# Experts' second weight parts on VectorE alone, first parts of the activations and the weighted bias on ScalarE, token rows after the last substitution

## The edit

The second parts of fc2 go from GpSimd to VectorE, which then makes those of both matrices. ScalarE makes the first part of the hidden activations after the gelu, and writes each expert's bias times the slots' weights into the row buffer; VectorE's work on a finished row becomes one instruction, product times weight plus that row. In the list of steps the logits of batches 0 to 2 and the count go ahead of the last `pv`, the token rows of all batches go behind the last logits, and the first weight parts come earlier. The buffers of weight parts are also allocated in another order.

```diff
-             [[("otr", 1, 1)], [("route", 0)]] + p2[:3] + [[("oT", 1, 1)], [("count",)], [("ytok", 0), ("xtok", 0)]] + p2[3:6] + out(1)[1:] + p2[6:]
+             [[("otr", 1, 1)]] + p2[:3] + [[("oT", 1, 1)]] + p2[3:6] + out(1)[1:] + p2[6:]
...
-             [[("otr", 1, 2)], [("route", 1)]] + p3[:3] + [[("oT", 1, 2)], [("ytok", 1), ("xtok", 1)]] + p3[3:6] + out(2)[1:] + p3[6:]
-             + [[("route", 2)], [("ytok", 2), ("xtok", 2)]]]
+             [[("otr", 1, 2)]] + p3[:3] + [[("oT", 1, 2)]] + p3[3:6] + out(2)[1:] + p3[6:]]
...
+        else:
+            o += [("route", i) for i in range(B - 1) if b == B - 1] + [("count",)] * (b == B - 1)
         o += [("pv", 1, b)]
...
-    o += [("otr", 1, B - 1)] + sum(out(B - 1), [])
-
-    o += [("wfirst", 0, 0), ("route", B - 1), ("ytok", B - 1), ("xtok", B - 1), ("choice", 0), ("choice", 1), ("rank", 0), ("rank", 1)]
-    o += [("wfirst", 0, 1), ("onehot", 0), ("slots", 0), ("gather", 0), ("wsplit", 0, 0), ("weights",), ("gates", 0), ("wsplit", 0, 1)]
-    o += [("wfirst", 1, 0), ("dispT", 0), ("up", 0, 0), ("onehot", 1), ("onehot", 2), ("slots", 1), ("gather", 1), ("slots", 2), ("gather", 2)]
-    o += [("hsplit", 0, 0), ("up", 0, 1), ("wsplit", 1, 0), ("dispT", 1), ("onehot", 3), ("wfirst", 1, 1), ("wsplit", 1, 1), ("slots", 3)]
+    last = sum(out(B - 1), [])
+    o += [("wfirst", 0, 0), ("otr", 1, B - 1), ("wsplit", 0, 0), last[0], ("wfirst", 0, 1)] + last[1:]
+    o += [("wfirst", 1, 0), ("wsplit", 0, 1), ("route", B - 1)] + [("ytok", i) for i in range(B)] + [("xtok", i) for i in range(B)]
+    o += [("wfirst", 1, 1), ("choice", 0), ("choice", 1), ("rank", 0), ("rank", 1), ("onehot", 0), ("slots", 0), ("gather", 0)]
+    o += [("wsplit", 1, 0), ("weights",), ("dispT", 0), ("gates", 0), ("up", 0, 0), ("onehot", 1), ("onehot", 2), ("slots", 1), ("gather", 1)]
+    o += [("slots", 2), ("gather", 2), ("hsplit", 0, 0), ("up", 0, 1), ("wsplit", 1, 1), ("dispT", 1), ("onehot", 3), ("slots", 3)]
...
+                    act.wait_ge(h_whole, 2 * e + half + 1)
+                    if e >= 2:
+                        wait_pe(act, ("down", e - 2, 1))
+                    ms = slice(half * (MT // 2), (half + 1) * (MT // 2))
+                    A(h_parts[e % 2][0][:, ms, :], out, ACT.Copy).then_inc(h_first, 1)
+                    if half:
...
+                        for s in range(2):
+                            A(eo[e % 2][:, s, :], b2b[:, e, :], ACT.Copy, scale=slot_gate[:, 2 * e + s:2 * e + s + 1]
+                              ).then_inc(bias_ready, 1)
...
-                elif kind == "wsplit" and step[2] == 0:
+                elif kind == "wsplit":
...
-                    link(V.tensor_copy(first, hidden))
                     give_back(up, V.tensor_tensor(second, hidden, first[:].bitcast(F32), ALU.subtract))
...
-                    give_back(step, V.tensor_tensor(row, big(slot, 2)[:, 0:D], b2b[:, e, :], ALU.add))
-                    after_give_back(step)
-                    V.tensor_scalar(row, row, slot_gate[:, 2 * e + s:2 * e + s + 1], None, ALU.mult).then_inc(eo_ready, 1)
+                    ins = V.scalar_tensor_tensor(out=row, in0=big(slot, 2)[:, 0:D], scalar=slot_gate[:, 2 * e + s:2 * e + s + 1],
+                                                 in1=row, op0=ALU.mult, op1=ALU.add)
+                    give_back(step, ins)
...
-                elif kind == "wsplit" and step[2] == 1:
-                    _, e, i = step
-                    pool.wait_ge(w_second[1], e)
-                    pool.wait_ge(w_first, NUMBER[step] + 1)
-                    first, second = w_parts[1][e % 2]
-                    G_.tensor_tensor(second[:], fcw[e % NW][1], first[:].bitcast(F32), ALU.subtract).then_inc(w_second[1], 1)
```

More of the change, by code:

```diff
@@ L546, in parts_of @@
                      for which in ("first", "second")] for i in range(2)]
-        w_parts = [parts_of("fc1", CT, HID), parts_of("fc2", MT, D)]
+        fc1_parts = parts_of("fc1", CT, HID)
+        d_parts = parts_of("input", CT, CAP)
         h_parts = parts_of("hidden", MT, CAP)
-        d_parts = parts_of("input", CT, CAP)
+        w_parts = [fc1_parts, parts_of("fc2", MT, D)]
         rows_order = [s for s in ORDER if s[0] in ("max", "kmax")]
@@ L714, in program @@
         ytok_stored, xtok_stored = sem("token_rows_stored"), sem("residual_rows_stored")
-        eo_ready = sem("expert_rows_ready")
+        gates_ready, bias_ready = sem("first_slot_weights_ready"), sem("weighted_bias_ready")
+        h_first = sem("hidden_first_parts")
         scattered = sem("expert_rows_added")
@@ L851, in _ @@
                     wait_pe(sp, ("probs", 1, b, NGS[1] - 1))
+                    if b == B - 1:
+                        sp.wait_ge(w_loaded[0], 16)
                     for e, i in (((1, 1),), ((0, 0),), ((0, 1), (1, 0)))[b - 1]:
@@ L1462, in _ @@
                             ins.then_inc(h_whole, 1)
+                    act.wait_ge(h_whole, 2 * e + half + 1)
[4 more added lines that the diff above has]
+                    if half:
+                        act.wait_ge(*((gates_ready, 1) if e == 0 else (ids_ready, e + 1)))
+                        if e == 0:
+                            act.wait_ge(b2_loaded, 16)
+                        if e >= 2:
+                            act.wait_ge(scattered, 16 * 2 * (e - 1))
+                        for s in range(2):
+                            A(eo[e % 2][:, s, :], b2b[:, e, :], ACT.Copy, scale=slot_gate[:, 2 * e + s:2 * e + s + 1]
+                              ).then_inc(bias_ready, 1)
                 elif kind == "wfirst" or kind == "wsplit" and step[1] >= 2:
                     _, e, i = step
-                    act.wait_ge(w_loaded[e % NW], 32 * (e // NW + 1))
+                    act.wait_ge(w_loaded[e % NW], 16 if e == 0 and i == 0 else 32 * (e // NW + 1))
                     if e >= 2:
@@ L1926, in _ @@
                         after_give_back(step)
+                        V.nop().then_inc(gates_ready, 1)
                     else:
@@ L1951, in _ @@
                     ms = slice(half * (MT // 2), (half + 1) * (MT // 2))
-                    dve.wait_ge(h_whole, 2 * e + half + 1)
+                    dve.wait_ge(h_first, 2 * e + half + 1)
                     if e >= 2:
@@ L1962, in _ @@
                     slot = filled(step)
[L1963 to L1966, removed]
+                    dve.wait_ge(bias_ready, 2 * e + s + 1)
                     row = eo[e % 2][:, s, :]
                     settle()
-                    give_back(step, V.tensor_tensor(row, big(slot, 2)[:, 0:D], b2b[:, e, :], ALU.add))
-                    after_give_back(step)
-                    V.tensor_scalar(row, row, slot_gate[:, 2 * e + s:2 * e + s + 1], None, ALU.mult).then_inc(eo_ready, 1)
+                    ins = V.scalar_tensor_tensor(out=row, in0=big(slot, 2)[:, 0:D], scalar=slot_gate[:, 2 * e + s:2 * e + s + 1],
+                                                 in1=row, op0=ALU.mult, op1=ALU.add)
+                    give_back(step, ins)
         @block.gpsimd
@@ L2073, in _ @@
                         pool.wait_ge(scattered, 16 * 2 * e)
-                    pool.wait_ge(eo_ready, 2 * e + s + 1)
+                    wait_done(pool, step, "dve")
                     G_.indirect_dma_start(out=d["out"], out_offset=bass.IndirectOffsetOnAxis(
```

## The program it belongs to

```python
# S = 1024 tokens, D = 256, E = 8 experts, HIDDEN = 1024, K = 2, C = K * S // E = 256 slots
u = jax.scipy.linalg.solve_triangular(A, v, lower=True)          # second attention
...
scores = jax.nn.softmax(xt @ wg, axis=-1)
gate_vals, idx = jax.lax.top_k(scores, K)
gate_vals = gate_vals / jnp.clip(jnp.sum(gate_vals, -1, keepdims=True), 1e-09)
...  # place of each token among its expert's C slots; those past C are dropped
disp = disp.at[idx[:, s], pos_safe].add(xt * valid[:, None])
h = gelu(jnp.einsum('ecd,edh->ech', disp, fc1_w) + fc1_b[:, None, :])   # exact gelu
eo = jnp.einsum('ech,ehd->ecd', h, fc2_w) + fc2_b[:, None, :]
y = y + g[:, None] * eo[idx[:, s], pos_safe]
x = x + y
```

## Baseline

| | |
|---|---|
| time, median of 3 | 816.64 us (815.1 to 820.79) |
| profiled execution, its own time | 821.3 us |
| its span in the profile | 819.4 us |
| granted TensorE clock, mean | 0.761 of full speed |
| busy: PE, DVE, ACT, POOL | 526.1, 586.3, 303.6, 249.6 us |
| chain of waits, share of the span | PE 21%, DVE 18%, issue 3%, ACT 3% |
| fc second parts, DVE (L1947) in the chain | 3% |
| fc second parts on POOL (L2056) | 8 of 5.13 us |
| first matmul of an expert | at 687.06 us |

### Profiler output for the unedited kernel

The page is one execution under the profiler, slowest core; times in us unless marked ns, Lnnn a source line. Parts: engine busy times, 40 slices in busy tenths (PEclk is TensorE's granted clock), DMA queues, the critical chain, the costliest instruction groups (busy, mean ns, idle before and its releaser), DMA issues. The chain is left out here.

```text
span 819.4 us, 18218 instructions
## 1 busy us (share of the span) xinstructions
PE 526.1 (64%) x7549; PEld 432.4 (53%) x7549; DVE 586.3 (72%) x1140; ACT 303.6 (37%) x723; POOL 249.6 (30%) x321
## 2 busy tenths in 40 slices
PE   0362665875759544337566576588979644688995
PEld 0252544764648443325444365466657434688995
DVE  6899699797969847766646675664464257999982
ACT  3354333543456330062553203632403241354440
POOL 2000000000000000104848815834840004558783
PEclk9875755986898786755586767696869856899998
DMA  8145041050000100760070050012121503554622
GB/s 309 41 80 116 1 89 28 1 117 1 2 0 2 52 0 20 156 136 4 3 155 6 23 104 8 6 35 70 34 56 39 182 31 128 180 136 135 194 27 26
DMA packets 48211, 56.07 MB, mean 68 GB/s; under 512 B 25136, under 2 KB 42048, under 8 KB 43648
## 3 DMA queue, kind: packets, MB, share of 16 engines
q1 hardware_dynamic: 44784, 49.90, 23.2%
q0 software_dynamic: 3344, 4.99, 3.4%
HBM read 43.15 MB, written 10.49 MB: 65 GB/s over the span
## 5 line engine op out<-in xcount | busy, mean ns | idle before, releaser
L882 PE MATMUL psum<-arena 32*32 32x16 f32 (+23 forms) x5713 | 365.4, 275 | 234.8 <-DVE arena L1589 76.5
L882 PEld LDWEIGHTS psum<-arena 128*32 128x32 f32 (+8 forms) x5713 | 289.9, 129 | 310.0 <-DVE arena L1589 79.2
L2045 POOL TENSOR_TENSOR arena<-arena 128x31 f32<-128x31 f32 (+15 forms) x124 | 68.6, 553 | 9.7
L2043 POOL TENSOR_TENSOR arena<-arena 128x31 f32<-128x31 f32 (+15 forms) x124 | 63.7, 514 | 9.7
L1381 ACT ACTIVATE psum<-psum,arena 128x256 f32<-128x256 f32 (+7 forms) x128 | 45.6, 363 | 31.7 <-DVE arena L1650 31.4
L2024 POOL DMA_DIRECT2D arena<-wq x1 | 0.9, 862 | 172.0 <-PE psum L882 172.0
L2065 POOL DMA_INDIRECT arena<-dispatched,arena x16 | 24.2, 1512 | 87.4 <-DVE arena L1932 83.1
L1559 DVE TENSOR_TENSOR_SCAN arena<-arena 128x255 f32<-128x255 f32 x64 | 42.5, 726 | 11.4 <-ACT arena L1293 11.3
L1660 DVE TENSOR_REDUCE arena<-psum 128x2 f32<-128x512 f32 (+1 forms) x48 | 41.3, 861 | 12.9 <-PE psum L882 12.2
L1350 ACT ACTIVATE arena<-psum 128x512 f32<-128x512 f32 (+1 forms) x48 | 35.3, 736 | 39.1 <-PE psum L882 39.0
L1457 ACT ACTIVATE psum<-psum,arena 128x256 f32<-128x256 f32 x64 | 24.6, 449 | 53.7 <-PE psum L882 53.7
(11 more groups left out here) (187 smaller groups left out, 1004.5 us busy)
## 6 DMA issues: line engine op xcount, KB each, us to landing
arena<-fc SPq DMA_DIRECT2D x16, 1024.0 KB, 5.0
arena<-parts SPq DMA_DIRECT2D x40, 256.0 KB, 4.5
parts<-arena SPq DMA_DIRECT2D x16, 384.0 KB, 3.6
arena<-parts SPq DMA_DIRECT2D x40, 128.0 KB, 5.2
arena<-arena SPq DMA_DIRECT2D x128, 8.0 KB, 1.8
arena<-xT SPq DMA_DIRECT2D x1, 1024.0 KB, 9.3
arena<-w1T SPq DMA_DIRECT2D x1, 1024.0 KB, 10.9
arena<-w2T SPq DMA_DIRECT2D x1, 1024.0 KB, 12.9
```

Of the source, the lines that this page charges most:

```text
L882: return nc.tensor.matmul(out, lhsT, rhs, start=start, stop=stop)
L2043: link(G_.tensor_tensor(tmp, A3[:, k + 1:BLK, k:k + 1].to_broadcast([P, rows, w]), X3[:, k:k + 1, 0:w].to_broadcast([P, rows, w]), ALU.mult))
L2045: ins = G_.tensor_tensor(X3[:, k + 1:BLK, 0:w], X3[:, k + 1:BLK, 0:w], tmp, ALU.add)
```

## On the chip

The edit saved 3.3% of the run time.

| | before | after |
|---|---|---|
| time, median | 818.7 us (815.1 to 821.9, 4 runs) | 791.2 us (790.2 to 793.0, 4 runs) |
| ratio after to before, 95% interval | | 0.967 (0.962 to 0.972) |
| profiled execution, its time and span | 821.3, 819.4 us | 791.8, 789.9 us |
| busy: PE, DVE, ACT, POOL | 526.1, 586.3, 303.6, 249.6 us | 515.3, 555.2, 326.1, 213.7 us |
| last block of the second batch's solution on VectorE | 557.6 us | 552.8 us |

The kernel is 3.3% faster, 27 us by the medians. The median before was 816.6 us when the forecast was made; a fourth run, of 821.9 us, makes it 818.7.

A forecast was written before the change was run, and what follows sets the result against it. VectorE was taken to bound the expert stage, TensorE after the change. Gains of 9, 2, 4 less 2 to 3, 1 and 0.4 us were summed to about 14.5 off 816.6: 802 us, range 793 to 810.

The forecast's parts named there:

- VectorE bounds the expert stage before, TensorE after, at about 12.3 us per expert: Expert loop: VectorE falls from a 15.5 us period to 11.5 us per expert, below TensorE's roughly 12.3, which then bounds.
- Two subtractions on VectorE cost 4.6 us where one beside GpSimd cost 5.91: Expert loop: without GpSimd's subtraction, VectorE's second parts of both matrices cost 4.6 us, less than fc1's 5.91 before.
- Closing the loop's gaps and a risen clock bring 11 us: Expert loop, 700 to 780 us: closing most of 11 us without matmuls brings 9, the rising clock another 2.
- the stalled conversion and the early weight parts bring 4 us, the token rows take 2 to 3 back: Ahead of the first expert: ending the 5.09 us conversion stall and earlier weight parts bring 4 us, token rows cost 2 to 3.
- Steps taken out of the substitutions bring 1 us: Substitution ahead of the experts: having fewer steps among its own saves 1 us.
- The tail is 0.4 us shorter: End of the kernel, behind the expert loop: a shorter tail saves 0.4 us.
- The feared case, ScalarE's queue holding the hidden buffers: Expert loop: copies and bias rows queued behind weight copies make TensorE wait, token rows lie exposed; gain vanishes, end 820 us.

## Afterwards

### Why the prediction was right in direction and wrong in size

The forecast was 802 us, 14.5 less than the 816.6 known then; measured were 791.2 us, 27 less than the 818.7 of all runs. The main cause of the measured outcome is that GpSimd's subtraction of the fc2 weights, up to 5.2 us per expert, held VectorE instructions that work in SBUF alone until it was done, and that VectorE also carried copies that ScalarE had room for. A 2.29 us subtraction of VectorE took 5.91 us beside it and ended 2.16 us after GpSimd's. With all of these engine shares put back and the new order kept, the kernel took 814.4 us; with them as in the change, 791.2: 23 of the 27 us. With GpSimd's subtraction alone put back it took 803.8 us, so this is the larger of the two parts tested singly; with the hidden activations' first parts alone put back, 796.4. In the stages that these two edits touch, their traces were 10.6 and 3.4 us longer.

- *VectorE bounds the expert stage before, TensorE after, at about 12.3 us per expert.* Right. The period was 12.25 to 12.40 us, and TensorE busy 20.00 of 20 us at full clock in three stretches on end. VectorE was busy 49.0 of these 60 us, about 10.0 per expert, where 11.5 had been estimated.
- *Two subtractions on VectorE cost 4.6 us where one beside GpSimd cost 5.91.* Right: all 16 took 2.28 to 2.29 us.
- *Closing the loop's gaps and a risen clock bring 11 us.* This is the step that failed. The term was mis-sized: the loop went from 115.0 to 100.6 us in the first pair of traces, 14.4 less, and from 122.4 in a second trace of the kernel before, 21.8 less. With all shares put back and the new order kept it was 119.0, 18.4 more than after. The forecast summed TensorE's idle time of 700 to 780 us only, and so left out the first 13 us of the loop. Its own limit, 8 times 12.3 us, set against the 115 us, would have given 16.6. And it took one trace's collisions for the kernel's: from the durations there, VectorE was held about 19.6 us inside the loop (5.30, 4.86, 5.96, 5.91 and 5.96 us for instructions that take 1.39, 0.17 and three times 2.29 alone), in the second trace 26.4.
- *Ahead of the experts the stalled conversion and the early weight parts bring 4 us, the token rows take 2 to 3 back.* About right in the sum, smaller in both terms. The conversion fell from 5.08 to 0.51 us, but from the first slots' tokens to the first expert matmul only 3 us went, 13.7 to 10.6, as now the gather ends last (2.40 us on GpSimd, then 4.23 us to land). The 2.40 us hold a wait that the forecast had no term for: the gather right behind it took 0.96 us, and this one began inside a subtraction of VectorE (663.54 to 665.83 us). From the last logits to those tokens it took 12.0 us in place of 10.6, the token rows' cost. The Trainium skill, "SBUF — State Buffer", section "Who interferes with whom", counts a cast among the instructions that can take the shared pair; the trace agrees, as the conversion from float32 to bfloat16 took those 5.08 us while GpSimd subtracted.
- *Steps taken out of the substitutions bring 1 us.* Held, though the first pair of traces seems to refute it with 8.6. The unchanged kernel took 77.1 us there in a second trace, against 75.8 after, and a kernel with the rows put back 77.7. The first trace's 84.4 us had a granted clock of 0.80 where the second had 0.90.
- *Ahead of that nothing changes.* No term stood for it, and rightly so, but 4.8 us of the first pair's 29.5 lie there, and 2.9 of the second's 29.6. The same instructions ended between 552.0 and 557.6 us in eight traces. This is luck of the execution and no gain.
- *The tail is 0.4 us shorter.* It was 2.0 shorter. The single instruction per row block accounts for 0.3 of it; the first 12 of the last 24 matmuls took 1.71 us in place of 2.94, 0.12 us apart in place of 0.21.
- *The feared case, ScalarE's queue holding the hidden buffers,* did not come: ScalarE was busy 65.7 of 100.6 us and in the chain of waits there is nothing but TensorE from 687 to 775 us.

The terms of the forecast add up to 13.4 to 14.4 us and not to 14.5, which changes nothing here. The span fell by 29.5 us in the first pair of traces. Beyond the terms, 3.4 us of this are the loop, 7.6 the substitutions' clock, 4.8 the steps ahead of them and 1.6 the tail; the stretch ahead of the experts gave 1.8 less than its term. Against the second trace of the kernel before the loop alone is 10.8 us beyond its term.

What stays open is how the 23 us divide beyond the two shares tested singly. One at a time put back they cost 12.5 and 5.2 us by the medians, together with bias and weighting 23.2; the weighted bias by itself was not tried, nor the two shares together without it.

### What to carry to other kernels

Where an instruction of VectorE shows several times its duration alone, compare its end with the end of GpSimd's instruction beside it: if what is left is the duration alone, it was held, and moving GpSimd's work onto VectorE can be cheaper than sharing it (2.29 us in place of 2.5 to 3.3 us held per expert, on the average of the loop). The reverse has a price too: GpSimd's DMA instructions that began inside a subtraction of VectorE took 0.6 to 2.1 us longer, so their places are worth a thought; no run here moved them. When a stage changes its limiting engine, size the gain as the whole stage before less the new engine's work for the whole stage, not as idle time in a window of it. And a stage's time from one trace carries that execution's clock and collisions: before a surprise in a stage is explained, trace the unchanged kernel once more.

### What the runs showed of the hardware

- The two traced executions of the unchanged kernel differ by 0.1 us in span and by over 7 us in two stages, in opposite directions. Through all runs the kernel before spread from 810.3 to 827.0 us; the one after from 790.2 to 793.0 in its four.
- GpSimd was held by VectorE as well. In the kernel before VectorE began a subtraction at 782.39 us and GpSimd one at 783.15; GpSimd's took 6.05 us where the five others that follow a DMA instruction of the same kind took 5.15 to 5.24 (the first two of the trace took 4.50 and 4.51). But who comes first by the rows does not always win: the conversion of 5.08 us began at 677.76, 0.36 us ahead of the subtraction of GpSimd that it ended behind. These are the two rows of VectorE's and GpSimd's timelines:

```profile
782.39 2.28 DVE L1947 TENSOR_TENSOR fc_second_parts<-arena,fc_first_parts 128x2048 fp32r<-128x2048 f32 x1
```

```profile
783.15 6.05 POOL L2056 TENSOR_TENSOR fc_second_parts<-arena,fc_first_parts 128x2048 fp32r<-128x2048 f32 x1
```

- GpSimd's indirect DMA instructions were held by VectorE's subtractions too. In the kernel after, the five that add rows to the output and began inside such a subtraction ended 1.44 to 1.46 us after its end and took 2.16 to 3.68 us; the others took 1.55 to 1.65. The three gathers that began so took 2.28 to 2.40 us and ended 0.82 to 0.95 us after it; the others took 0.94 to 1.01. The first of them is on the path ahead of the first expert. One pair of rows, VectorE's and GpSimd's:

```profile
738.99 2.29 DVE L1967 TENSOR_TENSOR fc_second_parts<-arena,fc_first_parts 128x2048 fp32r<-128x2048 f32 x1
```

```profile
740.12 2.62 POOL L2085 DMA_INDIRECT out<-arena  x1 [0.30 <-issue]
```

- The clock of the last 24 matmuls differed although the wait ahead of them hardly did. Before, TensorE had been idle 2.71 us, and they came 0.21 us apart until 809.7; after, it had been idle 2.51 us, and they came 0.12 us apart. The granted clock was 0.50 there before (806.7 to 809.6 us), the level of 1.2 GHz, and 1.00 after, that of 2.4 GHz. The Trainium skill, "TensorE: Matmul & The Clock Gate", section "What's actually happening", gives these two levels as the states of this clock, and the traces agree.
